# A transformer layer: the expert half with its channels on partitions, in steps of 512 tokens

## The edit

The activations now have the channels on partitions and 512 tokens along the row. A step is one chunk of 128 channels (two experts), with four chunks and the shared expert (64 channels, padded to 128) per group. The shared expert's weights are split into high and low like the others. There are no transposes of activations. The experts' weights of eight tiles are turned by TensorE into 8 rows of tokens, copied by ScalarE, and DMA writes each row to the 64 partitions of its expert, for every group. The routing works on eight tiles at once. Statistics, normalisation, turning and routing of batches 0 and 1, and the normalisation of batch 2, stand within the last four pairs of attention; batches 2 and 3 are turned and routed within the second half. The loops are written out.

```diff
+LAST_UNITS = {0: ("turn", 0), 1: ("turn", 1), 3: ("logits", 0), 4: ("turn", 2), 5: ("turn", 3), 6: ("logits", 1)}
...
+        sig = [b[:, i * HALF:(i + 1) * HALF] for b in (probs[5], heads) for i in range(2)]
+        expert_w = [probsT[i][:].rearrange("p j h q -> p (j h q)")[:, 0:KD * HALF]
+                    .rearrange("p (c q) -> p c q", c=KD) for i in (2, 0)]
+        weight_T = [b[0:E, :] for b in wide]
...
@@ SyncE
+            for g in range(GROUPS_F):
+                sp.wait_ge(f_weight_T_taken, g // 2 + 1)
+                if g == 0:
+                    sp.wait_ge(pv_done, PAIRS * 4 - 2)
+                elif g == 1:
+                    sp.wait_ge(pv_done, PAIRS * 4 - 1)
+                else:
+                    sp.wait_ge(f_weighed, (g - 1) * KD)
+                for e in range(E):
+                    sp.dma_start(expert_w[g % 2][e % 2 * I:(e % 2 + 1) * I, e // 2, :],
+                                 weight_T[g % 2][e:e + 1, :].unsqueeze(1).to_broadcast([1, I, HALF]))\
+                        .then_inc(expert_w_loaded[g % 2], 16)
...
@@ GpSimd
-            def weigh(g, par, j):
-                nc.gpsimd.tensor_tensor(sg, sg, weight[par][:, j, :].unsqueeze(2).to_broadcast([P, E, I]),
-                                        ALU.mult).then_inc(f_sigw, 1)
+            def weigh(g, c):
+                n = g * CHUNKS + c
+                pool.wait_ge(f_act, n + 1)
+                if c == 0:
+                    pool.wait_ge(expert_w_loaded[g % 2], (g // 2 + 1) * WEIGHT_LOADS * 16)
+                    at_least(pool, f_down, (g - 1) * GT)
+                nc.gpsimd.tensor_tensor(actT[g % 2][c], sig[n % 4], expert_w[g % 2][:, c, :],
+                                        ALU.mult).then_inc(f_weighed, 1)
...
@@ ScalarE
+            def take_weights(b):
+                sc.wait_ge(f_weight_T, b + 1)
+                for i in range(2):
+                    at_least(sc, expert_w_loaded[i], b * WEIGHT_LOADS * 16)
+                    last = nc.scalar.copy(weight_T[i], turned[0:E, i, :])
+                last.then_inc(f_weight_T_taken, 1)
+            def sigmoid(g, c):
...
+                at_least(sc, f_act, n - 3)
+                if n >= 4:
+                    sc.wait_ge(f_weighed, weighed_by(n - 4))
+                nc.scalar.activation(sig[n % 4][0:rows, :], s_ps[k][0:rows, 0:HALF], ACT.Sigmoid).then_inc(f_sig, 1)
...
@@ VectorE
+            def activate(g, c):
...
+                nc.vector.tensor_tensor(some, s_ps[k][0:rows, 0:HALF], some, ALU.mult).then_inc(f_silu, 1)
...
+                nc.vector.tensor_tensor(actT[g % 2][KD][0:I, :] if c == KD else some, s_ps[k][0:rows, HALF:2 * HALF],
+                                        some, ALU.mult).then_inc(f_act, 1)
...
+                    if n == PAIRS - 2:
+                        normalise_ffn(range(2 * e, 2 * e + 2), e % 2 == 1)
+                    if n == PAIRS - 1 and e < 4:
+                        normalise_ffn(range(2 * TB + 2 * e, 2 * TB + 2 * e + 2), e % 2 == 1)
...
+                    if n == PAIRS - 1 and e >= 4:
+                        route[e - 4](0)
...
+                    if (g, c) == (1, 0):
+                        route_groups(2)
+                    if (g, c) == (1, 1):
+                        route_experts(2)
+                    if (g, c) == (1, 2):
+                        dve.wait_ge(std_ready, 4)
+                        link(nc.vector.reciprocal(rstd[:, last_b:TILES], std[:, last_b:TILES]))
+                        route_ranks(2)
+                    if (g, c) == (1, 3):
+                        normalise_ffn(range(last_b, last_b + 4), True)
+                    if (g, c) == (1, 4):
+                        normalise_ffn(range(last_b + 4, TILES), True)
+                    if (g, c) == (2, 0):
+                        route_weights(2)
+                    if g == 3 and c < 4:
+                        route[c](3)
...
@@ TensorE
-            def act_T(g, j, routed):
-                for b in range(KD):
-                    nc.tensor.transpose(t_ps[0][:, tile_cols(b)], act[k][:, tile_cols(b)], ident[:])
-                nc.tensor.transpose(sh_ps[k][0:I, 2 * I:2 * I + P], act[k][:, EI:EI + I], ident[:])\
-                    .then_inc(f_actT, 1)
+            def wide_products(out_, high, low, g):
+                nc.tensor.matmul(out_, high, ffn_T_high[g], start=True, stop=False)
+                nc.tensor.matmul(out_, low, ffn_T_high[g], start=False, stop=False)
+                return nc.tensor.matmul(out_, high, ffn_T_low[g], start=False, stop=True)
+            def step(g, c):
+                n, k = g * CHUNKS + c, (g * CHUNKS + c) % 2
+                at_least(pe, f_act, n - 1)
...
+                for o, done in ((0, f_gates), (1, f_up)):
...
+                    wide_products(s_ps[k][:, half(o)], high, low, g).then_inc(done, 1)
+            def down(g, j):
...
+                for c in range(CHUNKS):
+                    last = nc.tensor.matmul(bank[:, tile_cols(j)], actT[g % 2][c][:, tile_cols(j)], wd[:, c, :],
+                                            start=(c == 0), stop=(c == CHUNKS - 1))
...
+            for g in range(GROUPS_F):
+                for c in range(CHUNKS):
+                    step(g, c)
+                    if g > 0 and c > 0:
+                        down(g - 1, c - 1)
```

More of the change, by code:

```diff
@@ L133, in build @@
         rden = sb("rden", [P, STEPS])
-        ffn_in = [xT[:, (6 + i) * HALF:(7 + i) * HALF].rearrange("p (t d) -> p t d", d=D) for i in range(2)]
-        ffn_T = [b[:].rearrange("p j h q -> p (j h q)")[:, 0:GT * P] for b in probsT[0:2]]
+        GROUPS_F = TILES // GT
+        CHUNKS = KD + 1
+        WEIGHT_LOADS = E
+        ffn_in = xT[:].rearrange("p (t d) -> p t d", d=D)
+        ffn_T = [xT[:, g * HALF:(g + 1) * HALF] for g in range(GROUPS_F)]
+        ffn_T_high = [b[:, i * HALF:(i + 1) * HALF]
+                      for b in (q_high_swap[0], k_high[0], q_high_swap[1], k_high[1]) for i in range(2)]
@@ L141, in build @@
+        ffn_T_low = [b[:, i * HALF:(i + 1) * HALF]
+                     for b in (q_low_swap[0], k_low[0], q_low_swap[1], k_low[1]) for i in range(2)]
         w_high, w_low = q_high[0], q_low[0]
         w_wide = wqk[:, 0, :]
[L143 to L146, removed]
@@ L147, in build @@
-        actT = [probs[4 + i][:, 0:(KD + 1) * P] for i in range(2)]
-        result = [wqk[:, 1, i * GT * D:(i + 1) * GT * D] for i in range(2)]
[L149 to L162, removed]
+        ws_high = k_high_swap[0][:, 0:4 * I].rearrange("p (o c) -> p o c", o=2)
@@ new lines, in build @@
+        ws_low = k_low_swap[0][:, 0:4 * I].rearrange("p (o c) -> p o c", o=2)
+        sig = [b[:, i * HALF:(i + 1) * HALF] for b in (probs[5], heads) for i in range(2)]
+        actT = [[b[:, i * HALF:(i + 1) * HALF] for b in (probs[3 * p], probs[3 * p + 1]) for i in range(2)]
+                + [probs[2][:, p * HALF:(p + 1) * HALF]] for p in range(2)]
+        expert_w = [probsT[i][:].rearrange("p j h q -> p (j h q)")[:, 0:KD * HALF]
+                    .rearrange("p (c q) -> p c q", c=KD) for i in (2, 0)]
@@ new lines, in build @@
+        weight_T = [b[0:E, :] for b in wide]
+        result = [wqk[:, 1, i * GT * D:(i + 1) * GT * D] for i in range(2)]
+        scores = [sb(f"scores{i}", [P, TB, E]) for i in range(2)]
+        biased = sb("biased", [P, TB, E])
+        group_score = sb("group_score", [P, TB, NG])
+        tie_g, above_g = sb("tie_g", [P, TB, NG, NG]), sb("above_g", [P, TB, NG, NG])
+        rank_g, keep_g = sb("rank_g", [P, TB, NG]), sb("keep_g", [P, TB, NG])
+        choice = sb("choice", [P, TB, E])
+        tie_e, above_e = sb("tie_e", [P, TB, E, E]), sb("above_e", [P, TB, E, E])
@@ L164, in build @@
+        rank_e = sb("rank_e", [P, TB, E])
+        picked = sb("picked", [P, TB, E])
+        total = sb("total", [P, TB])
+        rtotal = sb("rtotal", [P, TB])
+        weight = [sb(f"weight{i}", [P, TB, E]) for i in range(2)]
         s_ps = [pb(f"s_ps{i}", [P, N]) for i in range(2)]
@@ L225, in build @@
         f_weight = sem("f_weight")
+        f_weight_T = sem("f_weight_T")
+        f_weight_T_taken = sem("f_weight_T_taken")
+        expert_w_loaded = [sem(f"expert_w_loaded{i}") for i in range(2)]
         f_gates = sem("f_gates")
@@ L248, in tile_cols, with weighed_by @@
             return slice(t * P, (t + 1) * P)
[L253 to L269, removed]
+        def weighed_by(n):
+            return n // CHUNKS * KD + min(n % CHUNKS + 1, KD)
         def tile_of(block, k):
@@ L384, in _ @@
                         add_bo((2, 4, 7).index(e) + 1)
-            def weigh(g, par, j):
[L387 to L391, removed]
-                nc.gpsimd.tensor_tensor(sg, sg, weight[par][:, j, :].unsqueeze(2).to_broadcast([P, E, I]),
-                                        ALU.mult).then_inc(f_sigw, 1)
[L395 to L410, removed]
+                    if n == PAIRS - 1 and LAST_UNITS.get(e, ("",))[0] == "turn":
+                        low_T(LAST_UNITS[e][1])
```

(324 more changed lines are left out.)

190 lines of the change are left out of this document (63 added, 127 removed).

## The program it belongs to

```python
# x: (4, 1024, 128) float32; 16 heads of 64; 8 experts, 64 wide; the 4 best of them, from the 2 best of 4 groups
def attn(x):
    q, k, v = heads(x @ Wq), heads(x @ Wkv[:, :1024]), heads(x @ Wkv[:, 1024:])
    s = einsum('bhid,bhjd->bhij', q * 64 ** -0.5, k)
    p = where(causal_mask, 0.0, exp(s - max(s, -1)))
    out = einsum('bhij,bhjd->bhid', p, v) / (sum(p, -1) + 1e-8)
    return merge(out) @ Wo + bo

def ffn(x):                              # x: (4096, 128)
    scores = sigmoid(x @ gate_w.T)       # (4096, 8)
    scores_c = scores + correction_bias
    # the 2 groups of 2 experts with the highest sums, then the 4 highest experts of those
    cw = one_hot_sum(topk_idx) * scores; cw = cw / (sum(cw) + 1e-20) * 2.5
    y = einsum('eni,eih->enh', silu(x @ Wg[e]) * (x @ Wu[e]), Wd)
    return einsum('enh,ne->nh', y, cw) + silu(x @ Wg_s) * (x @ Wu_s) @ Wd_s

x = x + attn(layernorm(x))
x = x + ffn(layernorm(x))
```

## Baseline

| | |
|---|---|
| time, median of 3 | 1289.28 us (1284.95 to 1289.32) |
| the profiled execution's own time | 1285.01 us |
| its span | 1282.8 us |
| TensorE matmul busy | 1231.7 us (96%) |
| VectorE busy | 975.8 us (76%) |
| ScalarE busy | 897.5 us (70%) |
| GpSimd busy | 661.8 us (52%) |
| mean granted TensorE clock | 0.984 of full |
| DMA | 59.89 MB, mean 47 GB/s |

### Profiler output for the unedited kernel

The page is one execution under the profiler, slowest core; times in us unless marked ns, Lnnn a source line. Parts: engine busy times, 40 slices in busy tenths (PEclk is TensorE's granted clock), DMA queues, the critical chain, the costliest instruction groups (busy, mean ns, idle before and its releaser), DMA issues.

```text
span 1282.8 us, 36752 instructions
## 1 busy us (share of the span) xinstructions
PE 1231.7 (96%) x14536; PEld 917.3 (72%) x14536; DVE 975.8 (76%) x2077; ACT 897.5 (70%) x1961; POOL 661.8 (52%) x814
## 2 busy tenths in 40 slices
PE   4899999999999999999999999999999999879898
PEld 2677777777777777777777777777777777568786
DVE  5877777777777777777777777777777778778985
ACT  2677777777777777777777777777777777634343
POOL 1665555555555555555555555555555554223232
PEclk8899999999999999999999999999999999979999
DMA  7211212221112222222222212212211122000000
GB/s 194 50 47 47 51 46 48 51 50 38 39 45 51 52 51 51 52 51 51 51 51 51 51 46 49 51 43 51 51 43 38 41 50 67 2 1 17 9 17 25
DMA packets 34341, 59.89 MB, mean 47 GB/s; under 512 B 7104, under 2 KB 17408, under 8 KB 34176
## 3 DMA queue, kind: packets, MB, share of 16 engines
q1 hardware_dynamic: 29952, 55.50, 17.9%
q10 hardware_dynamic: 4224, 2.10, 0.5%
HBM read 5.15 MB, written 2.10 MB: 6 GB/s over the span
## 4 chain that ended last, share of the span: by engine, by line
PE 88%; DVE 6%; ACT 2%; issue 2%; POOL 1%; DMA 1%; SPq 0%; DVEq 0%; POOLq 0%; ACTq 0%
PE s_ps L896 30%; PE o_ps L935 19%; PE turned L910 14%; PE m_ps L864 10%; PE m_ps L855 10%; PE turned L1080 2%; PE turned L1070 1%; DVE neg_max L643 1%; DVE xT L683 1%; PE turned L1082 1%; POOL probs L392 1%; PE s_ps L1040 1%; PE s_ps L1041 1%; PE s_ps L1042 1%; DVE stats L602 1%
## 5 line engine op out<-in xcount | busy, mean ns | idle before, releaser
L643 DVE TENSOR_REDUCE neg_max<-s_ps 128x1 f32<-128x1024 f32 x512 | 621.4, 1214 | 250.4 <-PE s_ps L896 250.2
L363 POOL TENSOR_SCALAR probs<-probs,rden 128x128 f32<-128x128 f32 (+7 forms) x512 | 375.1, 745 | 466.5 <-DVE rden L660 466.5
L453 ACT COPY probsT<-turned 128x128 f32<-128x128 f32 (+7 forms) x512 | 325.1, 635 | 206.9 <-PE turned L910 205.9
L444 ACT ACTIVATE probs<-s_ps,neg_max 128x1024 f32<-128x1024 f32 (+7 forms) x512 | 380.5, 743 | 57.8 <-DVE s_ps L649 31.5
L935 PE MATMUL o_ps<-probsT,v 128*64 128x128 f32 (+1 forms) x3456 | 293.9, 308 | 0.0
L910 PEld LDWEIGHTS turned<-ident,probs 64*128 64x128 f32 x4608 | 204.4, 138 | 109.1 <-issue 70.2
L935 PEld LDWEIGHTS o_ps<-probsT,v 128*64 128x64 f32 x3456 | 212.1, 137 | 92.9 <-issue 69.3
L910 PE MATMUL turned<-ident,probs 64*128 64x64 f32 x4608 | 239.2, 227 | 4.6 <-POOL probs L363 2.8
L896 PE MATMUL s_ps<-k_high,q_high 64*128 64x512 f32 x512 | 232.8, 455 | 8.9 <-DMA k_low_swap<-k_low 7.2
L896 PE MATMUL s_ps<-k_high_swap,q_high_swap 64*128 64x512 f32 x512 | 233.0, 455 | 0.8 <-ACT probs L444 0.6
L896 PE MATMUL s_ps<-k_low_swap,q_high_swap 64*128 64x512 f32 x512 | 201.6, 394 | 0.0
(11 more groups left out here) (130 smaller groups left out, 1524.7 us busy)
## 6 DMA issues: line engine op xcount, KB each, us to landing
q_high_swap<-q_high SPq DMA_DIRECT2D x64, 256.0 KB, 3.5
q_low_swap<-q_low SPq DMA_DIRECT2D x64, 256.0 KB, 4.4
k_high_swap<-k_high SPq DMA_DIRECT2D x64, 128.0 KB, 2.2
k_low_swap<-k_low SPq DMA_DIRECT2D x64, 128.0 KB, 2.3
stream<-in_L_attn_x SPq DMA_DIRECT2D x4, 512.0 KB, 6.2
out<-wqk ACTq DMA_DIRECT2D x8, 256.0 KB, 2.3
wo<-in_L_attn_Wo SPq DMA_DIRECT2D x1, 512.0 KB, 6.9
wqk<-in_L_attn_Wq SPq DMA_DIRECT2D x1, 448.0 KB, 6.5
```

The source lines that it names most:

```text
L363: nc.gpsimd.tensor_scalar(pr[:, 0:(t + 1) * P], pr[:, 0:(t + 1) * P], rden[:, s % STEPS:s % STEPS + 1], 1.0, ALU.mult, ALU.mult).then_inc( ...
L444: nc.scalar.activation(probs[s % P_SLOTS][:, 0:(t + 1) * P], s_ps[k][:, 0:(t + 1) * P], ACT.Exp, bias=neg_max[:, s % STEPS:s % STEPS + 1], ...
L453: nc.scalar.copy(probsT[group % 3][:, row:row + t + 1, block % 2, :].rearrange("p j (r q) -> p r j q", r=2), turned[:, :, 0:(t + 1) * DH]. ...
L643: nc.vector.tensor_reduce(neg_max[:, s % STEPS:s % STEPS + 1], s_ps[k][:], AX.X, ALU.max, negate=True)\
```

## Forecast, written ahead of the run

TensorE was to bound the second half: eight groups 99 us plus 7 make 106, with 14 of waits, 4 first weights, 4 last store; attention some 7 longer; 24 us less overall. Forecast 1265 us, range 1242 to 1305.

## Timing with the edit

Run time went up by 12.2%.

| | before | after |
|---|---|---|
| time, median | 1289.25 us (1284.95 to 1289.32) | 1443.74 us (1442.74 to 1444.63) |
| span of the profiled execution | 1282.8 us | 1440.7 us |
| last value product of attention ends | 1119.5 us | 1128.5 us |
| from there to the end | 163.3 us | 312.2 us |

The ratio is 1.122, with a 95% interval of 1.1195 to 1.1244: slower by 12%. Attention is 9.0 us longer and the second half 149 us.

What follows compares the result with a forecast made beforehand.

Steps and rivals of the forecast that it cites:

- 264 GB/s if full: 4 us a group, hidden: Second half: each group's 1.05 MB of loads within SBUF priced from the kernel's start, 95 GB/s at DMA share 0.36.
- The rival that was named: Second half: single-partition loads at 27 GB/s, 38 us a group, kernel about 1445 us; chance of slower 0.32.
- The milder case of the prediction: Second half: single-partition loads at 55 GB/s cost 19 us a group, and the gain would be gone.
- The rest of the sum: Second half without load cost: TensorE 106 us, waits 14, first weights 4, last store 4; from near 1131 to near 1259.
- 12.4: Second half, TensorE per group in us: wide matmuls 6.9, down products 5.0, switching about 0.5; 99 us for eight groups.
- the terms named for it, 7.6, 9 and up to 7.4 us: Group 1, VectorE: products and addition 7.6 us, routing of eight tiles some 9, eight normalisations at up to 0.93 each.
- 14 us of waits: Second half: TensorE waits about 14 us for VectorE, owing to routings in groups 1 and 3 and normalisations in group 1.
- 7 us for the turns, logits and weight turns: Second half, TensorE: about 7 us for those remaining beside the eight groups' 99 us, making 106 us.
- 4 us each for the first weights and the last store: Ends of the second half: 4 us for the first weights and 4 us for the last store.
- 7 us of longer attention: Attention: prolonged by some 7 us, since normalisations and routings are added to a nearly full VectorE.
- near 1131: Forecast start of the second half, in us, with its end near 1259 us, 24 us less.
- TensorE as the limit of attention: Attention, just before its end: TensorE is the limit, 17 us holding 15.62 us of matmuls, VectorE 16.07.

## Review

### Why the prediction was wrong

The kernel was forecast at 1265 us, faster than 1289; it took 1443.74.

**The step that failed: "264 GB/s if full: 4 us a group, hidden".** This was the price of the new loads. Each group of 512 tokens spreads eight rows of expert weights to 64 partitions each, 1.05 MB, within SBUF. Its price was taken from the start of the kernel before, where 95 GB/s went with a DMA share of 0.36. That stretch reads from HBM and from many partitions of SBUF; each new load reads a single partition 64 times, and the eight of a group lie in partitions 0 to 7. They took 38.1 us for the first group and 36.3 us on average, at 28 GB/s, and eight times 36.3 us is 290 us of the 312 us that the second half took. This is the main cause, and it was shown: with the weights copied to all 128 partitions, so that each load reads 16 of them, and with the bytes, the destinations and the number of the loads unchanged, the kernel took 1256.97 us, 187 us less. The loads then moved 186 GB/s. Those of the first group took 7.0 us together, not 4, and from the second group on they were hidden. A busy share of one kind of transfer does not give the rate of another: the DMA engines were 0.9 busy at 28 GB/s.

**The limit belongs to neighbouring partitions.** With the weights copied in the same way, but only four source partitions for each load, eight apart, the kernel took 1269.41 us and the loads ran at 98 GB/s; with partitions 0 to 3 for every load, which also gives some experts the weights of others, it took 1504.04 us at 25 GB/s (each of these two, and the next, is one run). With the original loads issued in the order 0, 4, 1, 5, 2, 6, 3, 7, partitions 0 to 3 and 4 to 7 were read at once, 55 GB/s were moved and the kernel took 1337.67 us. The Trainium skill, SBUF — State Buffer, section Door 1: The DMA port swizzle, puts partitions 0 to 3 on one port and 4 to 7 on another, and gives 27.6 GB/s as measured for partitions 0 to 3; 28 GB/s here agree with it, and so does the doubling.

**The rival that was named was the one that happened.** The prediction gave slower a chance of 0.32, by these loads: at 27 GB/s 38 us a group and about 1445 us. Measured were 28 GB/s, 36.3 us a group and 1443.74 us, so the mechanism of this rival was right; that the total agrees to 2 us is in part chance, as the groups were some 2 us shorter each. What failed was the weight: no row showed such a read, and the price of a different read was used as the likeliest. The milder case of the prediction, 55 GB/s with 19 us a group and the gain just gone, was too cheap: with the loads in the alternating order 55 GB/s were moved, but a group took 23.1 us, and 1337.67 us is some 50 us more than the kernel before. The loads pause there after every second group (16 GB/s from 1175 to 1180 us), until both have landed and the weights are replaced; how much of the 4 us this explains was not measured.

**The rest of the sum came close, in part because its misses cancel.** It can be read in the kernel with the copied weights, whose loads are fast. There TensorE sets the pace of the late groups: 12.00 us busy in 12, and a group takes 11.4 us, where 12.4 had been summed. The weighings that open groups 1, 2, 3, 4, 5 and 6 (start, us, instruction, idle before it):

```profile
1149.74 1.30 POOL L406 TENSOR_TENSOR probs<-probs,probsT 128x512 f32<-128x512 f32 x1
...
1168.96 1.29 POOL L406 TENSOR_TENSOR probs<-heads,probsT 128x512 f32<-128x512 f32 x1 [4.48 <-DVE heads L822]
...
1184.43 1.28 POOL L406 TENSOR_TENSOR probs<-heads,probsT 128x512 f32<-128x512 f32 x1 [4.70 <-DVE heads L822]
...
1202.34 1.27 POOL L406 TENSOR_TENSOR probs<-probs,probsT 128x512 f32<-128x512 f32 x1 [4.09 <-DVE probs L822]
...
1215.02 1.28 POOL L406 TENSOR_TENSOR probs<-probs,probsT 128x512 f32<-128x512 f32 x1 [3.73 <-DVE probs L822]
...
1226.40 1.28 POOL L406 TENSOR_TENSOR probs<-heads,probsT 128x512 f32<-128x512 f32 x1 [3.73 <-DVE heads L822]
```

Group 1, with the routing of eight tiles and eight normalisations, takes 19.2 us and has VectorE 19.07 of 20 us busy; the terms named for it, 7.6, 9 and up to 7.4 us, make 24. Groups 1 to 4 together take 65.3 us, 19.7 more than four late ones, where 14 us of waits and 7 us for the turns, logits and weight turns had been put down. The two ends are dearer: 21.0 us from the last value product of attention (1128.7 us) to the first weighing of group 1, and 17.1 us from that of group 7 (1237.8) to the end, 38.1 us where two groups at 12.4 and 4 us each for the first weights and the last store make 33. Together the second half takes 126.2 us, where 128 had been summed.

The sum also has a slip: 1120 and 7 us of longer attention make 1127, but its second half starts "near 1131", which seems to hold the 4 us for the first weights that are added again behind it. Counted once, they leave 1261 us. The 1265 us for loads that hide stand beside 1256.97 measured.

Attention ended 9.0 us later in the changed kernel, where 7 had been summed. The prediction named TensorE as the limit of attention from a row that has VectorE busier, 16.07 of 17 us against 15.62. In the changed kernel VectorE is busy 46.10 of the 50 us from 1050 us on, after 42.57 before. That it is VectorE's added work which prolongs attention was not tested alone.

The windows behind those two figures for VectorE (kernel after, then before; the third value after the length is VectorE's):

```profile
1050.00:1100.00 50.00, 48.98 (x613) 36.84 (x612) 46.10 (x98) 39.11 (x88) 26.41 (x33) 1.00 0.19 44
```

```profile
1050.00:1100.00 50.00, 48.20 (x620) 35.39 (x618) 42.57 (x100) 36.97 (x81) 25.07 (x32) 1.00 0.19 44
```

TensorE's low clock in the second half (0.50 of full from 1158 to 1168 us, the 1.2 GHz level, with no matmul in that stretch) is a consequence: in the kernel with the copied weights, from 1126 us to the end, the stretches show 0.98 to 1.00. The longest of them:

```profile
1145.00:1240.00 95.00, 82.59 (x495) 71.56 (x493) 72.17 (x121) 27.22 (x47) 39.84 (x32) 0.98 0.32 85
```

### What to carry to other kernels

Before a row in SBUF is spread to many partitions by DMA, count from which partitions it is read: 1.05 MB a group read from eight neighbouring partitions cost 36 us, and 7 us from copies on 128 partitions, which cost one more instruction of VectorE, 0.69 us, per batch of 1024 tokens. Where a new transfer has a form that no row of the profile shows, its price is unknown, and that belongs in the chances. And where the read side limits, loads from partitions 0 to 3 and from 4 to 7 should alternate in the queue: the order alone gave 106 us (one run).

### What the hardware showed beyond that

- The rates of loads that follow each other in one queue add up when their sources allow it: 28 GB/s while all read from the same four neighbouring partitions, 51 where loads from two such fours meet, 55 when these alternate.
- DMA share tells how long engines hold packets, not what they move: 0.89 with 28 GB/s, 0.90 with 55, 0.72 with 186.
- Loads with four source partitions as their outermost dimension show a share of only 0.26 and 0.23, with 98 and 25 GB/s. That four engines move 25 GB/s from partitions 0 to 3, a little less than the 28 at a share of 0.9, is not explained.
